# Routing of the last batches in an attention and mixture-of-experts kernel: order of the last normalisation, earlier placement, gelu in PSUM

### What is the reference?

```python
x = x + conv(proj_w, softmax(theta(x)^T phi(x) / 8) x)      # 4 images, 1024 positions, 128 channels
t = tokens(x)                                               # [4, 1024, 128]
t = t + attention(layernorm(t))                             # one head, softmax over 1024 keys
z = layernorm(t).reshape(4096, 128)
logits = z @ Wg + bg                                        # 8 experts
top_w, top_i = top_k(logits, 2);  top_w = softmax(top_w)
for e in range(8):
    h = gelu(z @ W1[e] + b1[e])                             # 128 -> 512, exact gelu
    out += w_dense[:, e] * (h @ W2[e] + b2[e])              # 512 -> 128
t = t + out
```

### What was edited?

Five things change. The normalisation of batch 3's last pair, and the copy of batch 3's turned rows (`turned`), move ahead of the copies of the tile rows on ACT; DVE takes batch 3's logits before its tile loop. Batches 0 and 1 get their transposes, logits, ranks and places one pair earlier, and two more of batch 0's scatters are issued one step earlier. The first table of tiles is made at the end of the step before. Gelu writes back to its PSUM buffer instead of to SBUF, the two halves are read from there, and TensorE's next product into that buffer waits for the low half (`hl_ready`) instead of for the gelu. The weights of all batches are worked out in one go after the last tile instead of batch by batch.

```diff
 # POOL
                     if s == UNITS - 2:
                         for i in range(1, PAIRS):
+                            if i == PAIRS - 1:
+                                pool.wait_ge(rows_ready, 1)
+                                scatter(0, 2)
                             pair(i, (a, i - 1))
-                        pool.wait_ge(rows_ready, 1)
-                        scatter(0, BEFORE)
+                        scatter(2, 2)
                         continue
...
                     pair(0, before)
-                    scatter(BEFORE, IN_UNIT)
-                    for i in range(1, PAIRS):
-                        split_last(i - 1)
-                        scatter(BEFORE + IN_UNIT * i, min(IN_UNIT, 2 * T - BEFORE - IN_UNIT * i))
-            done_ = 2 * T
-            for b in range(B):
-                if b > 0:
-                    pool.wait_ge(rows_ready, b + 1)
-                    done_ = 0
-                scatter(2 * T * b + done_, 2 * T - done_)
+                    for i in range(PAIRS - 1):
+                        scatter(IN_UNIT * (i + 1), IN_UNIT)
+                        split_last(i)
+            for b in range(1, B):
+                pool.wait_ge(rows_ready, b + 1)
+                scatter(2 * T * b, 2 * T)
 # PE, pair(i)
                     if routed and i < 2:
-                        transposes(2 * i)
+                        transposes(3 * i)
...
-                    if routed and i < 2:
-                        transposes(2 * i + 1)
-                        logits(2 * i)
-                    if routed and i == PAIRS - 1:
+                    if routed and i == 0:
+                        transposes(1)
+                        logits(0)
+                    if routed and i == 1:
+                        logits(PAIRS - 1)
+                    if routed and i == 2:
                         rank(v - UNITS)
...
-                    if routed and i < 2:
-                        logits(2 * i + 1)
+                    if routed and i == 0:
+                        transposes(2)
+                        logits(1)
+                        logits(2)
 # PE, the tile loop
             def hidden(j, b, first):
                 pe.wait_ge(zt_ready, j + 1)
                 if not first:
-                    pe.wait_ge(h_ready, j - 1)
+                    pe.wait_ge(hl_ready, j - 1)
...
             rows_T(None, 0, 16)
+            rows_whole()
+            pe.wait_ge(sc_free, 2 + 4 * PAIRS * UNITS)
+            hidden(0, 0, True)
+            logits_whole()
             pe.wait_ge(pr_free[1], uses_before(UNITS + B - 1, 1) + 1)
             pe.wait_ge(rank_read, 2)
             rows_T(None, 1, 16)
-            pe.wait_ge(sc_free, 2 + 4 * PAIRS * UNITS)
-            hidden(0, 0, True)
-            rows_whole()
-            logits_whole()
             rows_T(2, 2, 16)
             pe.wait_ge(pv_free, T * UNITS + 2)
             hidden(1, 1, True)
+            rank(B - 1)
             rows_T(3, 3, 16)
...
                 if j == 2:
-                    rank(B - 1)
 # ACT
                     normalise(a, 2)
-                    rows_T(0)
-                    rows_T(1)
                     continue
                 if s == UNITS + 1:
                     rstds(*before)
                     normalise(*before)
+                    rows_T(0)
+                    turned()
                     continue
...
             nc.scalar.preload_act_table_set("gelu_and_others")
+            rows_T(1)

             def gelu(j):
                 b = j % 2
                 act.wait_ge(h_full, j + 1)
-                if j >= 2:
-                    act.wait_ge(hl_ready, j - 1)
-                nc.scalar.activation(h32[:, b, :], WIDE[b], ACT.Gelu, scale=1 / WS).then_inc(h_ready, 1)
+                nc.scalar.activation(WIDE[b], WIDE[b], ACT.Gelu, scale=1 / WS).then_inc(h_ready, 1)
...
-                cp(hh[:, b, :], h32[:, b, :]).then_inc(hh_ready, 1)
+                cp(hh[:, b, :], WIDE[b]).then_inc(hh_ready, 1)

             for j in range(NT):
                 gelu(j)
-                if j == 0:
-                    turned()
 # DVE
                     if routed and i == 2:
-                        logits_whole()
-                        tops(v - UNITS)
-                    if routed and i == PAIRS - 1:
                         place(v - UNITS)
...
-                    if routed and i == 2:
+                    if routed and i == 1:
+                        logits_whole()
+                        tops(v - UNITS)
                         picks(v - UNITS)
                     if u == UNITS - 1 and i > 0:
                         second_weights((i + 1) % PAIRS)
+                    if u == UNITS - 1 and i == PAIRS - 1:
+                        counted_tiles(takes[:], ALU.is_ge, TR)
+                        full_tiles(0, FIRST)
...
                 if s == UNITS:
                     for part in (newton_square, newton_slope, newton_end, shift):
                         part(*first_before)
-                    counted_tiles(takes[:], ALU.is_ge, TR)
...
                     last_unit_pair(0)
-                    full_tiles(0, FIRST)
-                    weigh(1)
                     last_unit_pair(1)
-                    second_weights(1)
                     logits_whole()
                     tops(2)
                     picks(2)
                     last_unit_pair(2)
                     place(2)
-                    weigh(2)
                     last_unit_pair(3)
...
-                nc.vector.tensor_tensor(hl[:, b, :], h32[:, b, :], hh[:, b, :], ALU.subtract).then_inc(hl_ready, 1)
+                nc.vector.tensor_tensor(hl[:, b, :], WIDE[b], hh[:, b, :], ALU.subtract).then_inc(hl_ready, 1)
...
+            second_weights(1)
+            counted_tiles(takes[:], ALU.is_ge, TR)
+            counted_tiles(touched[:], ALU.is_gt, 0)
+            logits_whole()
+            tops(B - 1)
+            picks(B - 1)
             for j in range(NT):
                 low_halves(j)
                 if j >= 2:
                     output(j - 2)
                 if j == 0:
-                    logits_whole()
-                    tops(B - 1)
-                    counted_tiles(takes[:], ALU.is_ge, TR)
-                if j == 1:
-                    picks(B - 1)
-                if j == 2:
                     place(B - 1)
                     nc.vector.tensor_copy(padrow[:], start[:]).then_inc(pad_ready, 1)
-                if j == 3:
+                if j == 2:
                     full_tiles(FIRST, SECOND)
-                if j == 5:
+                if j == 4:
                     last_counts()
...
             for j in (NT - 2, NT - 1):
                 output(j)
+            weigh()
             for k in range(T * B // 2):
-                if k == T * (B - 1) // 2:
-                    weigh(B - 1)
                 mixes(range(4 * k, 4 * k + 4))
```

More of the change, by code:

```diff
@@ L139, in build @@
         posi = sb("posi", [P, 2, B * T], U32)
-        gap = sb("gap", [P, T], F32)
-        egap = sb("egap", [P, T], F32)
-        den = sb("den", [P, T], F32)
+        gap = sb("gap", [P, B, T], F32)
+        egap = sb("egap", [P, B * T], F32)
+        den = sb("den", [P, B * T], F32)
+        spare = sb("spare", [P, 1], F32)
         WT = sb("WT", [P, 2, TT], F32)
@@ L181, in build @@
                   for at in (4 * TR, 4 * TR + 2 * HC * TR))
-        h32 = E32
         y32 = [t.bitcast(F32)[:, TR * b:TR * (b + 1)].rearrange("p (q c) -> p q c", q=2)
@@ L573, in _ @@
             IN_UNIT = 4
-            BEFORE = 2
             for s in STEPS:
@@ L1189, in pair @@
                     if routed and i < 2:
-                        transposed(2 * i)
+                        transposed(3 * i)
                     if u is not None:
@@ L1196, in pair @@
                         exponentials(*late, 0, 1)
-                    if routed and i < 2:
-                        transposed(2 * i + 1)
+                    if routed and i == 0:
+                        transposed(1)
                     if v is not None and v < UNITS:
@@ L1202, in pair @@
                         exponentials(*late, 1, 1)
+                    if routed and i == 0:
+                        transposed(2)
                     if v is not None and v < UNITS:
@@ L1210, in _ @@
                 before = pair_before(s)
-                def gaps(c):
-                    act.wait_ge(gap_ready, c + 1)
-                    nc.scalar.activation(egap[:], gap[:], ACT.Exp).then_inc(egap_ready, 1)
                 def normalise(a_, i):
@@ L1246, in _ @@
                         if i == PAIRS - 1:
-                            gaps(0)
                             second_weights(2)
@@ L1254, in _ @@
                         pair(i, (a, i - 1))
-                        if i == PAIRS - 1:
-                            gaps(1)
                         normalise(a, i - 1)
@@ L1270, in _ @@
                     rstds(a, 1)
-                    gaps(2)
                     normalise(a, 1)
@@ L1312, in _ @@
```

(20 more changed lines are left out.)

### Where does the old version spend its time?

How to read it: one execution, slowest core, us unless ns; L and a number is a source line. 1 busy time by engine, 2 the same in 40 slices (tenths; PEclk the granted TensorE clock), 3 DMA queues, 4 the chain that set the end, 5 groups by cost and what they waited for, 6 DMA issues and landing times.

```text
span 500.6 us, 12688 instructions
## 1 busy us (share of the span) xinstructions
PE 396.9 (79%) x3948; PEld 297.3 (59%) x3949; DVE 375.7 (75%) x1021; ACT 336.9 (67%) x639; POOL 321.3 (64%) x309
## 2 busy tenths in 40 slices
PE   2676768999979789989978877457889899999343
PEld 2334346666747466656745566435879798988221
DVE  2677899988888678889998897825886566666474
ACT  3635887886867599867758955365678787888211
POOL 9200134566799655789748877773678777887760
PEclk9977899999999999999999987767999999999755
DMA  6760000600000000000600111150254333331477
GB/s 210 180 75 0 1 1 1 168 5 2 1 1 0 2 1 1 3 2 0 169 1 13 39 39 50 54 128 27 55 135 120 106 92 87 97 88 45 133 221 251
DMA packets 43837, 32.62 MB, mean 65 GB/s; under 512 B 17686, under 2 KB 36905, under 8 KB 43785
## 3 DMA queue, kind: packets, MB, share of 16 engines
q1 hardware_dynamic: 39242, 22.59, 19.0%
q0 software_dynamic: 4544, 9.38, 5.5%
HBM read 18.33 MB, written 13.60 MB: 64 GB/s over the span
## 4 chain that ended last, share of the span: by engine, by line
PE 36%; DVE 24%; issue 10%; ACT 10%; POOL 8%; SPq 5%; DMA 5%; ACTq 0%; POOLq 0%; DVEq 0%
PE MX L699 11%; PE PV L699 9%; PE SC L699 9%; DVE mx L1529 7%; DVE EL L1552 4%; PE PR L699 4%; POOL zbuf L569 4%; POOL ybuf L688 2%; ACT E L1166 2%; ACT EH L1167 2%; DVE QK L1503 2%; ACT X L1075 1%; ACT QK L1075 1%; PE PR L964 1%; SPq L465 1%
## 5 line engine op out<-in xcount | busy, mean ns | idle before, releaser
L1166 ACT ACTIVATE E<-SC 128x512 f32<-128x512 f32 x128 | 77.2, 603 | 37.9 <-PE SC L699 31.0
L699 PE MATMUL PV<-VH,EH 128*128 128x129 f16 x512 | 98.1, 230 | 2.0 <-DVE TOK L1571 1.8
L699 PE MATMUL PV<-VH,EL 128*128 128x129 f16 x512 | 97.8, 227 | 0.0
L699 PE MATMUL PV<-VL,EH 128*128 128x128 f16 x512 | 97.7, 226 | 0.0
L699 PE MATMUL SC<-QK 128*128 128x512 f16 x320 | 90.0, 386 | 8.5 <-ACT EH L1167 6.3
L619 POOL TENSOR_TENSOR EL<-E,EH 128x1024 f32 (+1 forms) x28 | 59.6, 2128 | 56.9 <-ACT EH L1167 56.9
L1529 DVE TENSOR_REDUCE mx<-MX 128x1 f32<-128x1024 f32 x64 | 78.0, 1219 | 19.1 <-PE MX L699 18.8
L569 POOL DMA_INDIRECT zbuf<-ZZ,posi x64 | 70.8, 1106 | 29.2 <-issue 18.0
L688 POOL DMA_INDIRECT ybuf<-EL,yid x62 | 69.1, 1114 | 18.9 <-issue 18.6
L1754 DVE TENSOR_TENSOR EH<-E,EH 128x1024 f16<-128x1024 f32 x39 | 47.8, 1225 | 43.6 <-ACT EH L1075 43.5
L1167 ACT ACTIVATE EH<-SC 128x512 f32 (+1 forms) x128 | 77.6, 606 | 0.0
(11 more groups left out here) (230 smaller groups left out, 868.0 us busy)
## 6 DMA issues: line engine op xcount, KB each, us to landing
EH<-zbuf SPq DMA_DIRECT2D x39, 130.0 KB, 2.4
X<-in_x_dram SPq DMA_DIRECT2D x4, 512.0 KB, 5.3
zbuf<-zer SPq DMA_DIRECT2D x16, 128.0 KB, 4.9
X<-in_L_ffn_W_dram SPq DMA_DIRECT2D x1, 2048.0 KB
EL<-ybuf SPq DMA_DIRECT2D x4, 512.0 KB, 4.3
out_dram<-X SPq DMA_DIRECT2D x8, 256.0 KB, 5.0
W1H<-in_L_ffn_W_dram SPq DMA_DIRECT2D x4, 256.0 KB
W1L<-in_L_ffn_W_dram SPq DMA_DIRECT2D x4, 256.0 KB
```

The costliest lines, as they stand in the source:

```text
L699: return nc.tensor.matmul(o, w, r, start=start, stop=stop)
L1166: nc.scalar.activation(E32h[h][:, p, :], SC[:, p, :], ACT.Exp, scale=sc)
```

### What were the times without the change?

| | |
|---|---|
| time, median of 3 runs | 503.82 us (503.35 to 504.25) |
| the profiled execution's own time | 502.33 us |
| its span | 500.6 us |
| mean granted TensorE clock | 0.918 of full speed |
| PE busy | 396.9 us, 79% |
| DVE busy | 375.7 us, 75% |
| ACT busy | 336.9 us, 67% |
| POOL (GpSimd) busy | 321.3 us, 64% |

### What happened to the run time?

Run time went down by 2.8%.

The changed kernel takes 489.08 us (488.59 to 491.18, 4 runs) against 503.59 us before (502.82 to 504.25, 4 runs): ratio 0.972, 95% interval 0.969 to 0.975, 14.5 us faster. The profiled execution took 489.35 us, its span is 487.6 us. The forecast was 494.0 us (490.0 to 500.0): right in direction, too small in size.

What follows compares the result with a forecast made beforehand. GpSimd's scatters, issued in program order, were taken to bound the end. Terms of -9.5, -1, +0.7, 0 and 0 us summed to -9.8 us, giving 494.0 us, range 490.0 to 500.0.

Steps and rivals of the forecast that it cites:

- the limit: At the kernel's end: GpSimd (POOL), still scattering to ybuf until 485.48 us, sets the end, not TensorE, finished at 467.54 us.
- the gap: POOL's 9.55 us wait before batch 3: closes with batch 3's positions near 340 us, about -9.5 us.
- TensorE's new wait: Tile loop: TensorE's next hidden product waits for DVE's low half, expected to fit the tile period: 0.
- the way to 506 us: Tile loop: the hold adds 0.6 us to each of 39 tiles, TensorE becomes the limit; slower given 0.07.
- one scatter was taken as 1.27 us everywhere: POOL's scatters: apart from two gaps, each takes about 1.27 us, issue included.
- gelu's move: Tile loop: gelu left in PSUM costs only a hold on TensorE that fits the tile period: 0.
- the weights' arithmetic: After the last tile: it falls in the tail where DVE waits anyway: 0.
- Placing two batches a pair sooner: Batches 0 and 1: frees two scatters, 2.5 us, but batch 2's positions bound the next start: -1 us.
- two scatters ahead of a pair: Last attention units: two scatters now ahead of a pair can hold back its normalisation: +0.7 us.
- 0.3 us for the earlier batches: Batches 0 and 1: -1 us for placing them a pair sooner, with +0.7 us for a held-back normalisation.

### Why was the prediction right in direction and wrong in size?

**The cause of the measured outcome.** The kernel's end hangs on GpSimd, which issues all scatters in one order and in the kernel before is still issuing 19.0 us after TensorE has finished its last tile (467.52 us, the last scatter ends at 486.49 us). The change takes 14.5 us off by two things of similar weight. The earlier router of batch 3 closes a wait of GpSimd of 9.55 us; with the reordering alone, gelu kept in SBUF, the kernel took 497.52 us, 6.5 us less than the 503.99 us of the kernel before beside it. (Its other moves were not run by themselves, so how the 6.5 us split among them is not shown.) Leaving gelu in PSUM stops DVE's low-half subtraction from holding GpSimd's scatters; put on top of the reordering it is worth another 8.4 us (497.52 to 489.08 us), alone 4.0 us (500.03 us).

**Right: the limit, and the gap.** The forecast said that POOL, not TensorE, sets the end, that batch 3's positions would be ready near 340 us, and that the wait before batch 3 would close. (Its 485.48 us for the last scatter before is where that scatter starts.) The positions were ready at 339.2 us, and the wait went from 9.55 to 0.30 us. The limit held for the kernel before; in the kernel after GpSimd draws level with the tiles near the end (a scatter at 456.41 us begins 0.2 us after DVE has written its rows), and with the long hold described below removed it ended 6.3 us after TensorE's last product.

**Right: TensorE's new wait costs nothing.** TensorE now waits for the low half before it fills a PSUM buffer again; the forecast took this to fit into a tile's period, and named it as the way to 506 us if it did not. In the steady part of the loop a tile takes 2.97 us before and after, and from the first low half to the last the loop lasts 127.96 us before and 128.13 us with gelu moved to PSUM alone, 117.27 us with the reordering alone and 117.37 us with both. Of the instructions that waited for the low half, the whole trace after shows three of TensorE's matmuls, 3.3 us together, which the totals above do not show as lost:

```profile
L1738 DVE TENSOR_TENSOR EH<-SC,EH x20: 1210/1224/1225, 336.1 to 453.5; 128x1024 f16<-128x1024 f32 x20
...
  PE PV L696: 2.4, 2
...
  PE SC L696: 0.9, 1
```

**Wrong: one scatter was taken as 1.27 us everywhere, and gelu's move as 0.** This is the step that failed. The forecast read 1.27 us for a scatter with its issue from the scatters to zbuf, and gave gelu's move only the cost of TensorE's wait, 0. But over the 78 scatters to ybuf the kernel before spent 110.97 us, 1.42 us for each. A scatter that began while DVE subtracted two SBUF operands (gelu's result `h32` less its high half `hh`, 1.23 us per tile) with more than 0.2 us to run ended 0.84 us after that subtraction: 27 of 27 in the kernel before. One of them, with the subtraction:

```profile
383.45 1.23 DVE L1754 TENSOR_TENSOR EH<-E,EH 128x1024 f16<-128x1024 f32 x1 [1.01 <-ACT EH L1075]
384.13 1.39 POOL L688 DMA_INDIRECT ybuf<-EL,yid  x1 [0.30 <-issue]
```

In the kernel after, with gelu's result in PSUM, the subtraction lasts as long (1.22 us), 28 scatters begin under one and 0 are held:

```profile
383.45 1.22 DVE L1738 TENSOR_TENSOR EH<-PV,EH 128x1024 f16<-128x1024 f32 x1 [1.01 <-ACT EH L1076]
383.85 0.97 POOL L685 DMA_INDIRECT ybuf<-EL,yid  x1 [0.30 <-issue]
```

A scatter then takes 1.27 us with its issue. For 78 scatters that is 11.9 us (110.97 to 99.04 us, measured with the long hold described below removed), and 2.6 us more for the 16 scatters of batch 3 (22.94 to 20.32 us). The Trainium skill has the rule, in "SBUF — State Buffer", section "SBUF: two separate sides": DVE and GpSimd share a pair of SBUF ports as an exclusive lock, which a DVE instruction with two SBUF inputs takes against a GpSimd instruction that reads SBUF, and the one that comes second blocks. This case's traces agree for the subtraction, by 27 of 27 held against 0 of 28; that it is the ports which hold the scatter, no run here shows by itself.

**Wrong: the mixes at the end have no term.** Of the work after the last tile the forecast names only the weights' arithmetic, at 0, since DVE waits there anyway; that the mixes behind it could hold a scatter is not in it. With GpSimd and the tiles earlier, the loads of three batches had landed before DVE came to them, and DVE ran 48 mixes (each with two SBUF inputs) without a break:

```profile
458.95 8.49 DVE L1763 SCALAR_TENSOR_TENSOR TOK<-EL,WT,TOK 128x128 f32<-128x128 f32 x32
467.36 4.28 DVE L1763 SCALAR_TENSOR_TENSOR TOK<-VL,WT,TOK 128x128 f32<-128x128 f32 x16
```

The scatter begun at 461.51 us ended at 472.48 us, again 0.84 us after the last of these mixes (471.64 us). So the change gave back 10 us of GpSimd's time. With DVE made to wait after 8 mixes until the last scatter had landed, no scatter to ybuf took over 0.98 us and the kernel 485.68 us; with a break of DVE after every 8 mixes the kernel took 483.21 us. The hold thus cost the kernel some 3 to 6 us of its 489.08 us.

**Wrong in small terms.** Placing two batches a pair sooner was counted as 1 us gained, and two scatters ahead of a pair as 0.7 us lost. Batch 1's first scatter stayed at 298.8 us, since the normalised rows ahead of it came 2.5 us later, and batch 2 began 0.86 us later; what made those rows late was not tried. And the gap's 9.5 us did not come through whole in the reordering alone: the scatters moved into the time of the tile loop, where with gelu in SBUF they are held (2.1 us more for batch 2, 1.4 us for batch 3; GpSimd ended 6.2 us earlier). The two parts of the change thus support each other: 6.5 and 4.0 us alone, 14.5 us together. Added up, the last scatter ends 12.7 us earlier: 9.2 us from the gap and 2.6 us from batch 3's shorter scatters, 2.0 us from those to ybuf (11.9 us saved, 10 us lost to the long one), less 1.1 us for batch 2, which began later and took longer. Of these the forecast's 9.8 us had the gap alone, and 0.3 us for the earlier batches, which brought nothing.

**Still open.** Of the scatters that begin among the mixes some are held to the end of the row (one in the changed kernel, one with PSUM alone) and others pass in 0.97 us, such as those of 458.95 and 460.23 us in the changed kernel. What decides between them was not tried. The moment within a mix alone is not it: with PSUM alone one scatter begun 0.18 us into a mix took 1.01 us, ending 0.84 us after that one mix, and the next, also begun 0.18 us into a mix, was held to the end of the row.

### What carries over to other kernels?

Where GpSimd issues indirect DMAs on the path to the end, look at the lengths of single scatters and at what DVE runs when the long ones begin: an operand of DVE kept in PSUM instead of SBUF can be worth as much as a moved instruction (here 8.4 us on top of the 6.5 us of the reordering). Once GpSimd is faster, check the next stage for long unbroken rows of DVE instructions with two SBUF inputs, and try to break them: here a one-element instruction and a wait for its end after every 8 took the kernel from 489.08 to 483.21 us, though the trace does not show a break freeing a scatter. A wait closed on an engine counts in full only if the work behind it costs the same at its new place.

### What did the runs show of the hardware?

- DVE's subtraction of two SBUF operands (1.23 us) holds an indirect DMA of GpSimd that begins under it: all 53 scatters to ybuf that began with more than 0.2 us of one to run (27 in the kernel before, 26 with gelu put back into SBUF) ended 0.84 to 0.85 us after it. A scatter under way when it begins is not held (0.96 or 0.97 us in all 54 cases of these two traces).
- The same subtraction with one operand in PSUM (1.22 us, unchanged) holds none of the 28 scatters to ybuf that began under it in the kernel after, and none of 29 with PSUM alone.
- An unbroken row of 48 short DVE instructions, one every 0.265 us, held one scatter for 10.97 us, and in another kernel for 10.72 us. Two other scatters begun in each of these rows took 0.97 to 1.04 us.
